# A language-model tower on one core: the embedding stage brings its neighbours by shifted transfers and hands its normalisations to ScalarE

## The chip, the cores and the metric

The kernel runs on one core of a Trainium2 chip. The core has five engines that run side by side: TensorE (PE, with its weight loads as PEld), VectorE (DVE), ScalarE (ACT), GpSimd (POOL) and SyncE (SP). They meet through semaphores, and 16 DMA engines move data for all of them. The metric is the device time of one execution in microseconds (us); 1660.85 us is the median of 3 runs of the kernel before (1658.53 to 1664.74).

## The reference

The input is 128 sequences of 128 token ids. The work is an embedding with a convolution of three taps, an attention block without softmax, and a block with softmax attention and a mixture of 64 experts. The change touches the stage that computes the first line of the three below, and the second:

```python
h = tok(x, conv_w)                       # three gathered rows per token: its own, one from each neighbour
h = h + attn(layernorm(h))               # attn(y) = y + (A v * gate) @ Wo + bo,  A = relu(q k^T / 128)^2
h = h + ffn(layernorm(h))                # softmax attention, then 64 experts, two per token

def tok(ids, conv_w):                    # table_k = conv_w[:, :, k].T,  8000 x 128
    out[b, t] = table_0[ids[b, t - 1]] + table_1[ids[b, t]] + table_2[ids[b, t + 1]]   # zero outside the sequence

def attn(y):                             # y = layernorm(h); its own norm follows inside
    normed = layernorm(y) * ln_g + ln_b
    v, gate = split(silu(normed @ Wh + bh));  z = silu(normed @ Wqk + bqk)
    q, k = z * gamma[0] + beta[0], z * gamma[1] + beta[1]
    return ((relu(q @ k.T / 128) ** 2 @ v) * gate) @ Wo + bo + y
```

## The kernel before, in words

The program has four stages, phase1 to phase4, one after the other; the diff touches phase1 alone. phase1 holds a whole sequence on the 128 partitions, token t on partition t, and works on groups of G = 4 sequences, 32 groups in all. Each engine runs its own loop over the groups, software-pipelined: in iteration i an engine does the early steps of group i and the late steps of groups before it (`on(l)` in the code means "the steps for group i - l"). The first six iterations are written out, the others run two at a time inside a hardware loop (pipelined, L55), which counts semaphores in registers.

A group goes through these steps, by the lines of the kernel before:

- POOL copies the four columns of token ids (L196) and issues four gathers (L200). Each gather brings, for 128 tokens, a row of 384 numbers, the three taps beside each other, into the tile emb (two buffers).
- PE adds the neighbours: two matmuls of the group with the constant matrices down and up (L291, L292) move the first tap one partition down and the third one up, and sum them in the PSUM bank b_conv. DVE adds the middle tap and writes h0 (L391).
- DVE takes mean and variance of h0 (L397, L401). POOL raises the variances to the power -0.5 (L215, the tile rs), for the norm of the stage and for the one inside attention.
- DVE writes n, the doubly normalised rows (L361), u, the singly normalised rows (L367), and hb = h0 + bo (L370). POOL adds u and hb into h_all (L223), the residual that later steps add to.
- PE transposes n (L241), DVE scales it to nt (L338). PE multiplies nt by the weights: z (L257), the two halves of the gate (L258, L269) and v (L284). ACT applies silu (L305, L308, L315, L319), DVE makes q and k (L349), PE their product (L265), DVE and ACT the square of its positive part (L355, L312). PE multiplies by v (L251), DVE by the gate (L344), PE by Wo (L276), and DVE adds the result to h_all (L377).

SP has one more task in phase1: per group it issues two transfers of 528 KB that fill slots, a table in DRAM for the experts, with zeros and a marker (L175). It does so after the group's neighbour matmuls, and phase1 ends when the last of these has landed and every engine is through its list.

Around the change, the order on every engine is the order of the code, and waits are explicit: `after(eng, sem, n)` waits until n steps are counted.

Of the kernel before, what the change touches and what calls it, by code (L numbers as in the profile page):

```python
# [22 lines left out]
P = 128  # L23
# [3 lines left out]
G = 4  # L27
# [80 lines left out]
def phase1(nc, s, ins):  # L108
    with ExitStack() as ctx:
        def sb(name, shape, dt=F32):  # L110
            return ctx.enter_context(nc.sbuf_tensor("a_" + name, shape, dt))

        def sem(name):
# [10 lines left out]
        down = sb("down", [P, P])  # L124
        up = sb("up", [P, P])
        zrow = sb("zrow", [P, 8, ROW])
        h0 = [sb(f"h0_{i}", [P, G, P]) for i in range(2)]
        bn = sb("bn", [P, G, 6])
        mv = [sb(f"mv{i}", [P, G, 2]) for i in range(2)]
        ve = sb("ve", [P, 2, G])  # L130
        rs = [sb(f"rs{i}", [P, 2, G]) for i in range(2)]
        u = sb("u", [P, G, P])
        hb = sb("hb", [P, G, P])
        n = [sb(f"n{i}", [P, G, P]) for i in range(2)]
        nt = [sb(f"nt{i}", [P, N]) for i in range(2)]
        z = [sb(f"z{i}", [P, N]) for i in range(2)]
        q = [sb(f"q{i}", [P, N]) for i in range(2)]
        k = [sb(f"k{i}", [P, N]) for i in range(2)]
        gate = [sb(f"gate{i}", [P, 2, N]) for i in range(2)]
# [5 lines left out]
        bank = [ctx.enter_context(nc.psum_tensor(f"a_bank{i}", [P, 512], F32)) for i in range(8)]  # L145
        b_conv, b_n, b_x, b_y, b_s, b_vt0, b_vt1, b_o = bank

        loaded, shift_made, zero_made, zeroed = sem("loaded"), sem("shift_made"), sem("zero_made"), sem("zeroed")
        idx_ready = sem("idx_ready")
        emb_in = [sem(f"emb_in{i}") for i in range(2)]  # L150
        conv_done, h0_done, bn_done, mv_done = sem("conv"), sem("h0"), sem("bn"), sem("mv")
        ve_done, rs_done, u_done, hb_done, hu_done = sem("ve"), sem("rs"), sem("u"), sem("hb"), sem("hu")
# [6 lines left out]
        PAIR0 = 3  # L159

        with nc.Block() as block:
            @block.sync
            def _(sp):
                for dst, src in ((ids[:], ins["ids"]), (wqk[:], ins["Wqk"]), (wh[:], ins["Wh"]),
                                 (wo[:], ins["Wo"].rearrange("(c p) n -> p c n", p=P)),
                                 (bv[:], ins["bh"][:, 0:2 * P].to_broadcast([P, 2 * P])),
                                 (bo[:], ins["bo"].to_broadcast([P, P]))):
                    sp.dma_start(dst, src).then_inc(loaded, 16)

                sp.wait_ge(zero_made, 2)  # L170

                with sp.Fori(0, GROUPS) as i:
                    sp.wait_ge(conv_done, i + 1)
                    for part in range(E // GROUPS):
                        sp.dma_start(ins["slot_parts"][bass.ds((i * (E // GROUPS) + part) * P, P)],  # L175
                                     zrow[:]).then_inc(zeroed, 16)
                sp.wait_ge(zeroed, 16 * E)

            @block.gpsimd
            def _(pool):  # L180
                for m in (down, up):
                    nc.gpsimd.memset(m[:], 1.0).then_inc(shift_made, 1)
                pool.wait_ge(shift_made, 2)

                for m, way in ((down, 1), (up, -1)):
                    nc.gpsimd.affine_select(out=m[:], in_=m[:], compare_op=ALU.is_equal, fill=0.0, base=way,
                                            pattern=[[-1, P]], channel_multiplier=1).then_inc(shift_made, 1)
                pool.wait_ge(loaded, 16 * LOADS)

                def body(i, pair, par, on):  # L190
                    if on(0):

                        after(pool, conv_done, i - 1)
                        after(pool, h0_done, i - 1)
                        settle(pool, s)
                        nc.gpsimd.tensor_copy(idx[par][:], ids[:, bass.ds(i * G, G)]).then_inc(idx_ready, 1)  # L196
                        pool.wait_ge(idx_ready, i + 1)
                        settle(pool, s)
                        for t in range(G):
                            nc.gpsimd.indirect_dma_start(  # L200
                                emb[par][:, t, :], None, ins["table"],
                                bass.IndirectOffsetOnAxis(ap=idx[par][:, t:t + 1], axis=0),
                                bounds_check=VOCAB - 1, oob_is_err=False).then_inc(emb_in[par], 16)
                    if on(1):
                        g, b = i - 1, 1 - par

                        pool.wait_ge(mv_done, G * g + G)
                        after(pool, n_done, g - 1)
                        settle(pool, s)
# [3 lines left out]
                        pool.wait_ge(ve_done, 2 * g + 2)  # L213
                        settle(pool, s)
                        nc.gpsimd.tensor_tensor(rs[b][:].rearrange("p a t -> p (a t)"),  # L215
                                                ve[:].rearrange("p a t -> p (a t)"), s.expo[:],
                                                ALU.pow).then_inc(rs_done, 1)
                        pool.wait_ge(rs_done, g + 1)

                        pool.wait_ge(u_done, g + 1)  # L220
                        pool.wait_ge(hb_done, g + 1)
                        settle(pool, s)
                        nc.gpsimd.tensor_tensor(s.h[:, bass.ds(g * G, G), :], u[:], hb[:],  # L223
                                                ALU.add).then_inc(hu_done, 1)

                pipelined(pool, body, 1)

            @block.tensor
            def _(pe):
                pe.wait_ge(loaded, 16 * LOADS)  # L230
                pe.wait_ge(shift_made, 4)

                def body(i, pair, par, on):
                    g, b = i - 2, par
                    w, c = i - 3, 1 - par
                    x, d = i - 4, par
                    if on(2):
# [5 lines left out]
                    if on(4):  # L243
# [10 lines left out]
                    if on(2):  # L254
# [4 lines left out]
                    if on(3):  # L259
# [7 lines left out]
                    if on(2):  # L267
                        pe.wait_ge(z_done, g + 1)
                        nc.tensor.matmul(b_x[:], wh[:, 3 * P:4 * P], nt[b][:], start=True, stop=True).then_inc(g_ps, 1)  # L269
                    if on(4):  # L270
# [8 lines left out]
                    if on(2):  # L279
# [7 lines left out]
                    if on(0):  # L287

                        pe.wait_ge(emb_in[par], pair * 16 * G + 16 * G)
                        after(pe, h0_done, i)  # L290
# [4 lines left out]
                pipelined(pe, body, 4, PAIR0)  # L295

            @block.scalar
            def _(act):
                def body(i, pair, par, on):
                    g, b = i - 2, par  # L300
                    w = i - 3
                    if on(2):
# [3 lines left out]
                        after(act, vg_done, 2 * (g - 1))  # L306
# [1136 lines left out]
```

## Time and profile before

| | us |
|---|---|
| median of 3 runs | 1660.85 (1658.53 to 1664.74) |
| the profiled execution | 1658.87 |
| its span, first to last instruction | 1657.3 |
| phase1 in it, up to the first instruction of phase2 | 455.5 |
| PE busy | 1277.3 (77%) |
| DVE busy | 941.1 (57%) |
| POOL busy | 903.4 (55%) |
| ACT busy | 760.1 (46%) |
| mean granted clock of PE | 0.909 of 2.4 GHz |

The shares of the span are means over four stages with different limits, so the stage must be read by itself: by the busy time of each engine in its stretch, by who waits for whom in it, and by the DMA queues in it. q1 is the queue of transfers that SP issues, q0 that of transfers that POOL issues; both run on the same 16 DMA engines.

### The profile page before, as it was taken

To read this page: it belongs to the slowest core of one execution; us is meant where nothing else is said; L and a number is where in the kernel's file an instruction comes from. 1 tells how busy PE (TensorE), PEld (TensorE's weight loads), DVE (VectorE), ACT (ScalarE), POOL (GpSimd) and SP (SyncE) were. 2 spreads that over 40 slices of the span, in tenths; PEclk is the share of its full clock that TensorE was granted. 3 is DMA by queue.
4 is the path that set the end of the run, shared out by engine and by line. 5 is a ranking of instruction groups with operands and counts; after the bars stand their busy time and mean duration, and the time that the engine had idled before them with its cause. 6 is when DMAs were issued, how large, how long until landed. Compare 5 with 4: busy or idle time off the path is not lost. (4 is left out here: it accounts for less than half of the span.)

```text
span 1657.3 us, 38362 instructions
## 1 busy us (share of the span) xinstructions
PE 1277.3 (77%) x11541; PEld 985.5 (59%) x11542; DVE 941.1 (57%) x2804; ACT 760.1 (46%) x1481; POOL 903.4 (55%) x1158
## 2 busy tenths in 40 slices
PE   4888888888848988988888899852797878898800
PEld 1566666666726666666666676641676666777700
DVE  2777777777735777777777687841121212222267
ACT  0222232222237777767676677630342333343345
POOL 4556665555242577767676767674343333333423
PEclk9999999999969999999999999965998889899955
DMA  4434443343210111111111101101434244435289
GB/s 127 144 133 163 140 143 135 135 151 120 72 65 2 65 54 50 49 47 40 39 37 36 36 33 60 36 33 30 141 125 156 89 159 149 132 96 168 72 281 327
DMA packets 77945, 168.60 MB, mean 102 GB/s; under 512 B 15303, under 2 KB 45814, under 8 KB 75760
## 3 DMA queue, kind: packets, MB, share of 16 engines
q1 hardware_dynamic: 53456, 118.10, 20.4%
q0 software_dynamic: 24352, 48.72, 9.7%
q8 instruction: 80, 1.31, 0.3%
q14 instruction: 57, 0.47, 0.1%
HBM read 92.00 MB, written 87.88 MB: 109 GB/s over the span
## 5 line engine op out<-in xcount | busy, mean ns | idle before, releaser
L567 POOL DMA_INDIRECT slots<-b_rows,b_sidx x256 | 255.7, 999 | 95.0 <-issue 92.3
L1293 POOL DMA_INDIRECT back<-c_yl,c_dl x101 | 98.2, 972 | 171.1 <-DVE c_yl L1253 146.4
L918 DVE TENSOR_REDUCE b_mxp<-b_s 128x16 f32<-128x2048 f32 x64 | 146.8, 2293 | 50.4 <-PE b_s L645 50.1
L200 POOL DMA_INDIRECT a_emb<-in_table,a_idx x128 | 133.8, 1045 | 59.7 <-issue 32.1
L1219 ACT ACTIVATE c_ht<-c_ph,c_b 128x128 f32<-128x128 f32 x256 | 73.0, 368 | 191.2 <-PE c_ph L1175 191.2
L1149 PE MATMUL c_ph<-c_xtl,w 128*128 128x384 f32 (+2 forms) x264 | 99.5, 533 | 27.8 <-DVE c_xtl L1244 27.3
L804 ACT ACTIVATE b_et<-b_s 128x2048 f32<-128x2048 f32 x64 | 119.2, 1862 | 3.1 <-PE b_s L660 3.0
L1293 POOL DMA_INDIRECT back<-c_y,c_d x64 | 62.1, 971 | 92.7 <-DVE c_y L1270 77.8
L1211 ACT ACTIVATE c_htl<-c_ph,c_b 128x384 f32<-128x384 f32 (+2 forms) x132 | 76.8, 587 | 73.9 <-PE c_ph L1149 70.5
L1265 DVE TENSOR_SCALAR c_xt<-c_px,vec 128x128 f32<-128x128 f32 x64 | 26.2, 410 | 145.1 <-DMA back<-c_y,c_d 79.7
L1175 PE MATMUL c_ph<-c_xt,w 128*128 128x128 f32 x512 | 79.4, 304 | 35.1 <-DVE c_xt L1265 29.8
L319 ACT ACTIVATE a_v<-a_vpre 128x512 f32<-128x512 f32 x64 | 37.7, 630 | 128.1 <-DVE a_vpre L383 128.1
L223 POOL TENSOR_TENSOR h_all<-a_u,a_hb 128x512 f32 (+1 forms) x32 | 40.7, 1273 | 102.1 <-DVE a_hb L370 102.1
L645 PE MATMUL b_s<-b_kp,b_q 32*128 32x256 f32 x1024 | 78.4, 422 | 22.9 <-issue 13.7
L841 ACT ACTIVATE b_kp<-b_x,b_side 128x512 f32<-128x512 f32 x64 | 46.3, 773 | 105.4 <-PE b_x L753 105.4
L1175 PEld LDWEIGHTS c_ph<-c_xt,w 128*128 128x128 f32 x512 | 70.9, 215 | 38.9 <-DVE c_xt L1265 30.8
L305 ACT ACTIVATE a_z<-a_bank,vec 128x512 f32<-128x512 f32 x32 | 22.0, 687 | 153.3 <-PE a_bank L257 153.3
L1149 PEld LDWEIGHTS c_ph<-c_xtl,w 128*128 128x128 f32 x264 | 50.6, 210 | 68.2 <-DVE c_xtl L1244 33.1
L257 PE MATMUL a_bank<-a_nt,a_wqk 128*128 128x512 f32 x64 | 41.4, 734 | 57.6 <-DVE a_nt L338 57.6
L660 PE MATMUL b_s<-b_qa,b_kp 32*128 32x128 f32 x2048 | 76.3, 286 | 10.4 <-DVE b_mxp L918 10.2
L660 PEld LDWEIGHTS b_s<-b_qa,b_kp 32*128 32x128 f32 x2048 | 64.1, 189 | 25.2 <-DVE b_mxp L918 23.0
L1186 PE MATMUL c_py<-w,c_ht 128*128 128x128 f32 x512 | 73.1, 290 | 1.0 <-DVE c_y L1270 1.0
(177 smaller groups left out, 3387.2 us busy)
## 6 DMA issues: line engine op xcount, KB each, us to landing
w<-in_w SPq DMA_DIRECT2D x64, 576.0 KB
slots<-a_zrow SPq DMA_DIRECT2D x64, 528.0 KB, 3.4
back<-b_zeros SPq DMA_DIRECT2D x16, 1024.0 KB, 4.1
d_got<-back SPq DMA_DIRECT2D x32, 512.0 KB, 6.0
out<-d_res POOLq DMA_DIRECT2D x32, 256.0 KB, 5.5
c_x<-slots SPq DMA_DIRECT2D x64, 66.0 KB
slots<-b_rows,b_sidx POOLq DMA_INDIRECT x256, 2.3
c_xl<-slots SPq DMA_DIRECT2D x16, 198.0 KB, 4.2
```

What stands on the lines that cost most here:

```text
L200: nc.gpsimd.indirect_dma_start(emb[par][:, t, :], None, ins["table"], bass.IndirectOffsetOnAxis(ap=idx[par][:, t:t + 1], axis=0), bounds_c ...
L567: nc_g.indirect_dma_start(ins["slots"], bass.IndirectOffsetOnAxis(ap=sidx[d8 % 2][:, 2 * t + kk:2 * t + kk + 1], axis=0), rows[d8][:, t, k ...
L645: last = nc.tensor.matmul(p_s[:, pair_cols(r4, half)], q[c][lane4, t * P:(t + 1) * P], kp[c][lane4, :, t * P:(t + 1) * P], start=True, sto ...
L660: last = nc.tensor.matmul(p_s[:, at:at + P], kp[buf][lane4, eo, t * P:(t + 1) * P], qa[h][lane4, 2 * half + eo, :], start=True, stop=True)
L804: nc.scalar.activation(et[h][:].rearrange("p a k n -> p (a k n)"), p_s[:], ACT.Exp).then_inc(ex_done, 1)
L918: V.tensor_reduce(mxp[:, 16:16 + 4 * P].rearrange("p (k r z) -> p r k z", k=4, z=32)[:, :, :, 0], p_s[:].rearrange("p (r k j) -> p r k j", ...
L1149: nc.tensor.matmul(p_h[ch][:, 0:n * P], w12[b1_][:, ch * P:(ch + 1) * P], xtl[:, first * P:(first + n) * P], start=True, stop=True).then_i ...
L1175: last = nc.tensor.matmul(p_h[b1_ % 2][:, ch * P:(ch + 1) * P], w12[b1_][:, ch * P:(ch + 1) * P], xt0[:], start=True, stop=True)
L1186: last = nc.tensor.matmul(p_y[:, 0:P], ht0[b2_ % 2][:, ch, :], w12[b2_][:, FF + ch * P:FF + (ch + 1) * P], start=(ch == 0), stop=(ch == FC ...
L1211: nc.scalar.activation(htl[:, ch, first * P:(first + n) * P], p_h[ch][:, 0:n * P], ACT.Gelu_apprx_tanh, bias=b1[:, bass.ds(e * FC + ch, 1) ...
L1219: nc.scalar.activation(ht0[b % 2][:, ch, :], p_h[b % 2][:, ch * P:(ch + 1) * P], ACT.Gelu_apprx_tanh, bias=b1[:, bass.ds(e * FC + ch, 1)]) ...
L1293: nc.gpsimd.indirect_dma_start(ins["back"], bass.IndirectOffsetOnAxis(ap=index, axis=0), rows, None, bounds_check=2 * TOKENS - 1, oob_is_e ...
```

## The change

Within phase1:

- The neighbour matmuls on PE, the matrices down and up and the bank b_conv go. Instead SP issues, per group, two transfers from SBUF to SBUF: rows 0 to 126 of the first tap of emb to rows 1 to 127 of a tile prev, and rows 1 to 127 of the third tap to rows 0 to 126 of a tile next. The rows that no transfer writes were set to zero once, by POOL. The two stand in SP's list ahead of the group's two zero fills, and wait until the group's gathers have landed and until the group two before has used the tile. DVE makes h0 with two additions in place of one.
- The gathers take their indices from ids directly (no copy), emb has three buffers and gate three. POOL's order in an iteration turns round: first the powers for group i - 2, then the gathers of group i. POOL computes besides -mean, -mean times both powers, and 1 + the first power.
- n and the residual move to ACT, four activations each per group, with scale and bias per partition: n = rs1 * h0 - mean * rs1, and h_all = (1 + rs0) * h0 - mean * rs0. POOL's addition into h_all, and u and hb on DVE, go. DVE adds bo to h_all in a step of its own.
- One iteration more lies between the gather and the end of a group (a lag of 5 in place of 4), and every iteration is written out; there is no hardware loop and no count in registers in phase1.

```diff
-        idx = [sb(f"idx{i}", [P, G], I32) for i in range(2)]
-        emb = [sb(f"emb{i}", [P, G, TAPS * P]) for i in range(2)]
+        emb = [sb(f"emb{i}", [P, G, TAPS * P]) for i in range(3)]
+        prev, next_ = two("prev", [P, G, P]), two("next", [P, G, P])
...
+        def every_group(body):
+            for i in range(GROUPS + LAG):
+                body(i, lambda l, i=i: 0 <= i - l < GROUPS)
...
-                with sp.Fori(0, GROUPS) as i:
-                    sp.wait_ge(conv_done, i + 1)
+                for i in range(GROUPS):
+                    sp.wait_ge(emb_in[i % 3], 16 * G * (i // 3 + 1))
+                    after(sp, h0_done, i - 1)
+                    sp.dma_start(prev[i % 2][1:P], emb[i % 3][0:P - 1, :, 0:P]).then_inc(shifted[i % 2], 16)
+                    sp.dma_start(next_[i % 2][0:P - 1], emb[i % 3][1:P, :, 2 * P:3 * P]).then_inc(shifted[i % 2], 16)
                     for part in range(E // GROUPS):
...
+                    if on(2):
+                        m, b = i - 2, i % 2
+
+                        pool.wait_ge(mv_done, G * m + G)
...
+                    if on(0):
+
+                        after(pool, h0_done, i - 2)
+                        for t in range(G):
+                            nc.gpsimd.indirect_dma_start(
+                                emb[i % 3][:, t, :], None, ins["table"],
...
-                        nc.tensor.matmul(b_conv[:], down[:], emb[par][:, :, 0:P], start=True, stop=False)
-                        nc.tensor.matmul(b_conv[:], up[:], emb[par][:, :, 2 * P:3 * P], start=False,
-                                         stop=True).then_inc(conv_done, 1)
...
+                        act.wait_ge(rs_done, 2 * m + 2)
+                        after(act, nt_ps, m - 1)
+                        for t in range(G):
+                            last = nc.scalar.activation(n[a][:, t, :], h0[a][:, t, :], ACT.Identity,
+                                                        bias=rs[a][:, MR1, t:t + 1], scale=rs[a][:, RS1, t:t + 1])
...
+                        for t in range(G):
+                            last = nc.scalar.activation(s.h[:, m * G + t, :], h0[a][:, t, :], ACT.Identity,
+                                                        bias=rs[a][:, MR0, t:t + 1], scale=rs[a][:, ONE_RS0, t:t + 1])
+                        last.then_inc(hu_done, 1)
...
+                        dve.wait_ge(emb_in[k1 % 3], 16 * G * (k1 // 3 + 1))
+                        dve.wait_ge(shifted[a], 32 * (k1 // 2 + 1))
+                        after(dve, n_done, k1 - 1)
+                        after(dve, hu_done, k1 - 1)
+                        V.tensor_tensor(h0[a][:], prev[a][:], emb[k1 % 3][:, :, P:2 * P], ALU.add).then_inc(half_done, 1)
+                        dve.wait_ge(half_done, k1 + 1)
+                        V.tensor_tensor(h0[a][:], h0[a][:], next_[a][:], ALU.add).then_inc(h0_done, 1)
```

What SP issues in phase1, before, from the last load of constants (a_bo) on. The seven rows behind it are one hardware loop, which runs once per group:

```order
L168 DMA a_bo<-in_bo 128x128
L172 UNCONDITIONAL_BRANCH [waits a_zero_made]
L172 ISA
L175 ISA [waits a_conv]
L175 DMA slots<-a_zrow 128x1056
L175 ISA
L175 DMA slots<-a_zrow 128x1056
L172 REGISTER_ALU
L172 COMPARE_AND_BRANCH
```

And now, groups 0 to 2, the others alike (a_emb_in and a_h0 count landed gathers and finished h0):

```order
L173 DMA a_bo<-in_bo 128x128
L180 DMA a_prev0<-a_emb0 127x4x128 [waits a_emb_in0,a_zero_made,a_edges]
L181 DMA a_next0<-a_emb0 127x4x128
L184 DMA slots<-a_zrow 128x1056 x2
L180 DMA a_prev1<-a_emb1 127x4x128 [waits a_emb_in1]
L181 DMA a_next1<-a_emb1 127x4x128
L184 DMA slots<-a_zrow 128x1056 x2
L180 DMA a_prev0<-a_emb2 127x4x128 [waits a_h0,a_emb_in2]
L181 DMA a_next0<-a_emb2 127x4x128
```

Each group's two zero fills now stand behind two transfers of 127 rows, each row in four pieces of 128 numbers, and the next group's transfers stand behind the fills.

On POOL, one group in the middle of phase1, before (from the residual of one group to that of the next):

```order
L223 TENSOR_TENSOR h_all<-a_u,a_hb 128x512 [waits a_hb,a_rs,a_u]
L196 COPY a_idx<-a_ids 128x4 [waits a_conv,a_h0]
L200 DMA a_emb<-in_table,a_idx 128x384 [waits a_idx_ready]
L200 DMA a_emb<-in_table,a_idx 128x384 x3
L210 TENSOR_SCALAR a_ve<-a_mv 128x4 [waits a_mv]
L211 TENSOR_SCALAR a_ve<-a_mv 128x4
L215 TENSOR_TENSOR a_rs<-a_ve,expo 128x8 [waits a_ve]
L223 TENSOR_TENSOR h_all<-a_u,a_hb 128x512 [waits a_hb,a_rs,a_u]
```

And now (x7 are gathers of the first groups, issued together):

```order
L219 DMA a_emb<-in_table,a_ids 128x384 x7
L202 ISA
L202 TENSOR_SCALAR a_ve<-a_mv 128x4 [waits a_mv]
L203 TENSOR_SCALAR a_ve<-a_mv 128x4
L205 TENSOR_SCALAR a_nm<-a_mv 128x4
L207 TENSOR_TENSOR a_rs<-a_ve,expo 128x8 [waits a_ve]
L211 TENSOR_TENSOR a_rs<-a_rs,a_nm 128x8 [waits a_pow]
L214 TENSOR_SCALAR a_rs<-a_rs 128x4
L219 DMA a_emb<-in_table,a_ids 128x384 x4
```

The wait for DVE's u and hb in the middle of POOL's list is gone, and the gathers now stand behind the powers of the group two before them, that is, behind that group's h0.

## Rows read from the trace of the kernel before

**Rows 1.** Busy time (times) by engine in phase1: its middle, and its drain.

```profile
core 0: us, PE busy (x) PEld busy (x) DVE busy (x) ACT busy (x) POOL busy (x), PEclk, DMA share, GB/s
100.00:400.00 300.00, 262.10 (x1424) 194.02 (x1422) 227.98 (x611) 85.94 (x138) 177.22 (x206) 0.98 0.41 140
...
426.40:455.50 29.10, 26.08 (x179) 22.10 (x177) 20.04 (x42) 8.22 (x14) 3.36 (x4) 1.00 0.10 38
```

**Rows 2.** Waits in the middle of phase1: total us, times, longest us.

```profile
POOL h_all L223 <- DVE a_hb L370: 72.4, 23, 3.4
...
DVE a_n L361 <- POOL a_rs L215: 31.3, 20, 1.9
```

**Rows 3.** Timeline of POOL, one group: start us, length us, operation [idle before].

```profile
212.70 1.27 POOL L223 TENSOR_TENSOR h_all<-a_u,a_hb 128x512 f32 x1 [3.12 <-DVE a_hb L370]
...
214.98 1.16 POOL L200 DMA_INDIRECT a_emb<-in_table,a_idx  x1 [0.89 <-POOL a_idx L196]
...
219.05 1.00 POOL L200 DMA_INDIRECT a_emb<-in_table,a_idx  x1 [0.30 <-issue]
...
220.96 1.68 POOL L215 TENSOR_TENSOR a_rs<-a_ve,expo 128x8 f32<-128x8 f32 x1 [0.18 <-POOL a_ve L211]
225.77 1.27 POOL L223 TENSOR_TENSOR h_all<-a_u,a_hb 128x512 f32 x1 [3.13 <-DVE a_hb L370]
```

**Rows 4.** The tile emb: h0's addition, ns and first to last start; landing of gathers.

```profile
L391 DVE TENSOR_TENSOR a_h<-a_bank,a_emb x32: 675/678/692, 21.3 to 425.7; 128x512 f32<-128x512 f32 x32
...
DMA to landing us min/median/max: 3.0/3.2/5.3
```

**Rows 5.** Timeline of PE, the first neighbour matmul.

```profile
17.45 2.05 PE L291 MATMUL a_bank<-a_emb,a_down 128*128 128x512 f32 x2 [17.45 <-DMA a_emb<-in_table,a_idx]
```

**Rows 6.** Timeline of SP, the first instruction of phase2.

```profile
455.52 0.34 SPq L515 DMA_DIRECT2D b_wq<-in_wq  x1
```

**Rows 7.** DMA queues, 100 to 400 us: packets, MB, share; an issue.

```profile
q0 software_dynamic: 5813, 17.85, 20.6%
q1 hardware_dynamic: 6430, 24.19, 20.5%
...
slots<-a_zrow SPq DMA_DIRECT2D x46, 528.0 KB, 3.1
```

**Rows 8.** DMA queue q1, 1580 to 1640 us (phase4).

```profile
q1 hardware_dynamic: 14573, 14.48, 71.3%
```

**Rows 9.** DMA queue q1, 455.4 to 458 us (first loads of phase2).

```profile
q1 hardware_dynamic: 426, 0.19, 27.3%
...
b_wq<-in_wq SPq DMA_DIRECT2D x1, 64.0 KB, 1.9
```

**Rows 10.** Timeline of PE and DVE, from one z to the next.

```profile
217.74 1.12 PE L257 MATMUL a_bank<-a_nt,a_wqk 128*128 128x512 f32 x2 [1.78 <-DVE a_nt L338]
...
223.09 1.89 PE L284 MATMUL a_bank<-a_wh,a_nt 128*128 128x256 f32 x8
...
227.13 0.68 DVE L391 TENSOR_TENSOR a_h<-a_bank,a_emb 128x512 f32<-128x512 f32 x1
228.06 0.87 DVE L397 BATCH_NORM_STATS2 a_bn<-a_h 128x6 f32<-128x128 f32 x4 [0.25 <-DVE a_h L391]
...
229.27 0.81 DVE L338 TENSOR_SCALAR a_nt<-a_bank,vec 128x512 f32<-128x512 f32 x1
...
230.21 1.12 PE L257 MATMUL a_bank<-a_nt,a_wqk 128*128 128x512 f32 x2 [1.29 <-DVE a_nt L338]
```

**Rows 11.** Busy time and granted clock in two groups, columns as in Rows 1.

```profile
191.10:204.80 13.70, 12.76 (x63) 9.03 (x63) 10.10 (x28) 3.77 (x6) 8.34 (x10) 0.88 0.33 106
204.80:217.70 12.90, 11.16 (x62) 8.33 (x62) 10.04 (x28) 3.75 (x6) 7.68 (x9) 1.00 0.47 167
```

**Rows 12.** One activation with scale and bias per partition: ns, phase2.

```profile
L854 ACT ACTIVATE b_nn<-h_all,b_rs x128: 477/490/498, 468.9 to 1040.4; 128x128 f32 x80, 128x128 f32<-128x128 f32 x48
```

More of the change, by code:

```diff
@@ L111, in sb, with two @@
             return ctx.enter_context(nc.sbuf_tensor("a_" + name, shape, dt))
+        def two(name, shape, dt=F32):
+            return [sb(f"{name}{i}", shape, dt) for i in range(2)]
         def sem(name):
@@ L123, in phase1 @@
         bo = sb("bo", [P, P])
-        down = sb("down", [P, P])
-        up = sb("up", [P, P])
         zrow = sb("zrow", [P, 8, ROW])
-        h0 = [sb(f"h0_{i}", [P, G, P]) for i in range(2)]
+        h0 = two("h0_", [P, G, P])
         bn = sb("bn", [P, G, 6])
-        mv = [sb(f"mv{i}", [P, G, 2]) for i in range(2)]
+        mv = two("mv", [P, G, 2])
         ve = sb("ve", [P, 2, G])
[L131 to L139, printed above, removed]
+        nm = sb("nm", [P, G])
+        rs = two("rs", [P, 5, G])
+        n = two("n", [P, G, P])
+        nt, z, q, k = (two(x, [P, N]) for x in ("nt", "z", "q", "k"))
+        gate = [sb(f"gate{i}", [P, 2, N]) for i in range(3)]
         vpre = sb("vpre", [P, G, 2 * P])
@@ L144, in phase1 @@
         vg = sb("vg", [P, 2, N])
[L145 to L152, printed above, removed]
+        bank = [ctx.enter_context(nc.psum_tensor(f"a_bank{i}", [P, 512], F32)) for i in range(7)]
+        b_n, b_x, b_y, b_s, b_vt0, b_vt1, b_o = bank
+        loaded, edges, zero_made, zeroed = sem("loaded"), sem("edges"), sem("zero_made"), sem("zeroed")
+        emb_in = [sem(f"emb_in{i}") for i in range(3)]
+        shifted = [sem(f"shifted{i}") for i in range(2)]
+        half_done, h0_done, bn_done, mv_done = sem("half"), sem("h0"), sem("bn"), sem("mv")
+        ve_done, pow_done, rs_done, hu_done, hb_done = sem("ve"), sem("pow"), sem("rs"), sem("hu"), sem("hb")
         n_done, nt_ps, nt_done = sem("n"), sem("nt_ps"), sem("nt")
@@ L158, in phase1, with seqs @@
         LOADS = 6
-        PAIR0 = 3
+        LAG = 5
+        RS0, RS1, MR0, MR1, ONE_RS0 = range(5)
+        def every_group(body):
+            for i in range(GROUPS + LAG):
+                body(i, lambda l, i=i: 0 <= i - l < GROUPS)
+        def seqs(k):
+            return s.h[:, k * G:(k + 1) * G, :]
         with nc.Block() as block:
@@ L180, in _, with body @@
             def _(pool):
[L181 to L187, printed above, removed]
-                pool.wait_ge(loaded, 16 * LOADS)
[L190 to L209, printed above, removed]
+                for b in range(2):
+                    nc.gpsimd.memset(prev[b][:], 0.0).then_inc(edges, 1)
+                    nc.gpsimd.memset(next_[b][:], 0.0).then_inc(edges, 1)
+                pool.wait_ge(loaded, 16 * LOADS)
+                def body(i, on):
+                    if on(2):
+                        m, b = i - 2, i % 2
+                        pool.wait_ge(mv_done, G * m + G)
+                        after(pool, n_done, m - 1)
+                        after(pool, hu_done, m - 1)
+                        after(pool, rs_done, 2 * m)
                         nc.gpsimd.tensor_scalar(ve[:, 0, :], mv[b][:, :, 1], EPS, None, ALU.add).then_inc(ve_done, 1)
@@ L230, in _, with body @@
                 pe.wait_ge(loaded, 16 * LOADS)
[L231 to L237, printed above, removed]
+                def body(i, on):
+                    g, b = i - 3, (i - 3) % 2
+                    w, c = i - 4, (i - 4) % 2
+                    x, d = i - 5, (i - 5) % 2
+                    if on(3):
                         pe.wait_ge(n_done, g + 1)
@@ L305, in body @@
                         nc.scalar.activation(z[b][:], b_x[:], ACT.Silu, bias=s.vec[:, C_BQK:C_BQK + 1]).then_inc(z_done, 1)
-                        after(act, vg_done, 2 * (g - 1))
+                        after(act, vg_done, 2 * (g - 2))
                         act.wait_ge(g_ps, 2 * g + 1)
-                        nc.scalar.activation(gate[b][:, 0, :], b_y[:], ACT.Silu, bias=s.vec[:, C_BG0:C_BG0 + 1]).then_inc(g_done, 1)
-                    if on(3):
+                        nc.scalar.activation(gate[g % 3][:, 0, :], b_y[:], ACT.Silu, bias=s.vec[:, C_BG0:C_BG0 + 1]).then_inc(g_done, 1)
+                    if on(4):
                         act.wait_ge(r_done, w + 1)
@@ L312, in body @@
                         nc.scalar.activation(at[:], r[:], ACT.Square).then_inc(at_done, 1)
+                    if on(3):
+                        act.wait_ge(g_ps, 2 * g + 2)
+                        nc.scalar.activation(gate[g % 3][:, 1, :], b_x[:], ACT.Silu, bias=s.vec[:, C_BG1:C_BG1 + 1]).then_inc(g_done, 1)
                     if on(2):
[L314 to L315 removed]
+                        act.wait_ge(rs_done, 2 * m + 2)
[3 more added lines that the diff above has]
+                                                        bias=rs[a][:, MR1, t:t + 1], scale=rs[a][:, RS1, t:t + 1])
+                        last.then_inc(n_done, 1)
+                    if on(3):
                         after(act, vt_ps, 2 * (g - 1))
@@ L372, in body @@
[L372 to L379 removed]
+                        V.tensor_scalar(r[:], b_s[:], 0.0, 1.0 / P, ALU.max, ALU.mult).then_inc(r_done, 1)
```

145 lines of the change are left out of this document (63 added, 82 removed).

## Prediction

> **What bounds phase1 now.** I read the busy times of the stage first, since the change touches nothing else. In its middle no engine is full: PE works 262.1 of 300 us, DVE 228.0, POOL 177.2, ACT 85.9, and the 16 DMA engines 0.41 of the time [rows 1]. So the pace comes from a ring of waits. The waits name it: POOL stands 72.4 us, in 23 groups, for hb from DVE before it may add the residual, and DVE stands 31.3 us for the powers from POOL [rows 2]. The timeline of POOL shows the ring for one group: residual at 212.70, four gathers from 214.98 to 220.05, powers until 222.64, then the wait of 3.13 us, and the next residual at 225.77 [rows 3]. h0 is added at 21.3 for the first group and at 425.7 for the last, so a group takes 404.4 / 31 = 13.05 us [rows 4]. The first neighbour matmul starts at 17.45, when the first gathers have landed [rows 5], and phase2 begins at 455.52 [rows 6], 29.1 us behind the last h0 [rows 1].
>
> **What the change takes away.** The ring goes: POOL's residual and its wait leave, and so do n and u on DVE. POOL then has, per group, its powers with three more operations of four or eight numbers (about 3.3 us, the 2.5 us seen plus these) and its gathers (5.1 us) [rows 3]. ACT had 85.9 / 23 = 3.7 us per group [rows 1] and gets eight activations of 0.49 us [rows 12], at most 3.9 us: 7.7 of 13 us, hidden. PE loses two matmuls of 512 columns. What remains is the ring of PE and DVE. In [rows 10] a z starts at 217.74 and the last product with v ends at 224.98, 7.24 us later. From there DVE has, now, one half of the bias addition and a first addition (0.68 us each, as one operation of this size [rows 4]), with waits of about 0.2 us at each end and 0.25 us between dependent operations. From the second addition to nt are 2.14 us (227.13 to 229.27), and 0.94 more to the next z. Sum: 7.24 + 0.2 + 0.68 + 0.68 + 0.25 + 2.14 + 0.94 = 12.1 us. By the engines alone phase1 would gain 32 times 0.95 us, some 30 us. The straight-line code matters only on this ring, and I put nothing on it beside these waits.
>
> **What it adds, and where it goes.** Per group SP now issues two transfers of 127 rows with four pieces of 512 B each, 508 pieces. The trace has no transfer like it: every transfer of before that I found moves 128 rows, 8 for each of 16 DMA engines. 127 is a prime number; it can't be cut into 2 to 16 equal parts of whole rows. So either an uneven split exists, or one DMA engine carries all 508 pieces. No row decides this.
>
> The price of a piece on one DMA engine comes from the queues. In phase4 q1 has 14573 packets of 994 B on average in 60 us at a share of 71.3%: 0.713 x 16 x 60 us / 14573 = 47 ns each [rows 8]. In the middle of phase1 it has 6430 of 3762 B in 300 us at 20.5%: 153 ns [rows 7]. The line through the two gives 28.5 ns at 512 B. The first loads of phase2 are packets of 446 B on average: 0.273 x 16 x 2.6 us / 426 = 26.7 ns [rows 9], which agrees. Bounds: not under the pure rate of the long packets, 153 / 3762 x 512 = 20.8 ns, and not over the 47 ns of a packet of twice the size. I take 28.5, between the two nearest rows.
>
> Spread over 16 engines, the two transfers cost 2 x 508 x 28.5 ns / 16 = 1.8 us of all engines per group. With 5.4 us for the gathers and the zero fills (20.6% + 20.5% of 300 us, over 23 groups [rows 7]) that is 7.2 us of 12, and hidden. On one engine a transfer takes 508 x 28.5 ns = 14.5 us, the pair 29.0 us, and this engine still has its sixteenth of gathers and fills, 5.4 us: 34.3 us per group, against 12.1 for all else. This is the end I take, for the prime number.
>
> The Trainium skill, page "DMA: Bandwidth & Descriptors", section "Why a DMA increments its semaphore by 16 and not by 1", has a rule for it: a transfer uses the largest number of engines up to 16 that divides the slowest dimension on both sides, and 127 partitions give 1; on SP's queue these are the lowest-numbered engines, so both transfers would share the same one. By that rule the sum is the one above; no run so far shows it. The same page, section "Why small descriptors are slow (HBM only)", says that transfers from SBUF to SBUF do not pay for small pieces. By that the price would be the pure rate of long packets, and the time the low end below; the 26.7 ns row is of loads from DRAM, and does not speak to it.
>
> **The sum.** Is that engine ever idle for want of an issue? The transfers of group i wait for its gathers and for h0 of group i - 2. Once the transfers of i - 2 have landed, h0 takes about 1.6 us, mean and variance 1.3 (228.06 to 229.27 [rows 10]), the powers 3.3, the gathers 5.1 and 3.2 to land [rows 4]: 14.5 us, while those of i - 1 take 29. So they are queued in time, and the engine runs through. The attention steps of a group, 12 us, lie beneath as well; PE will be idle two thirds of the time, and its granted clock at the lower of its two levels does not matter there. The fills stand in the same queue and are counted in the 5.4.
>
> Phase1 then ends at: first gathers landed 17.5 us, 31 groups of 34.3 = 1063, the last pair 29.0, its landing 1.9 (the issue to landing of a small load [rows 9]), h0 1.6, and the drain of 29.1 as before: 1142 us, against 455.5. That is 687 us more. The profiled execution took 1658.87 us, 2 us under the median of 1660.85; 1658.87 + 687 = 2346 us. With 20.8 ns a group takes 26.5 us: 17.5 + 822 + 21.1 + 32.6 = 893, that is 437 more, 2096 us. With 47 ns a group takes 53.2: 1747, 1291 more, 2950 us.
>
> **Rivals.** *The transfers are spread, or cut unevenly over most engines.* Then the ring of PE and DVE sets the pace at 12.1 us, and the time is 1659 - 30 = 1629 us. For it: every transfer seen so far is spread. Against: the prime. It has a limit of its own: PE's wait between the product with v of one group and z of the next grows beyond the 1.3 to 1.8 us seen now (the idle time before z in [rows 10]), since the neighbour matmuls that filled a part of it are gone. In a group with the granted clock at half (0.88 in the mean from 191.1 to 204.8) PE works 12.76 instead of 11.16 us [rows 11]; the old ring hid that, the new one would not. If six in ten groups lose 1.6 us, the gain is gone. This is the rival on the other side: faster as long as fewer groups run so; with a third of them, 1646 us.
>
> *The two transfers of a group run on two different engines.* Then the pair takes 14.5 us, a group 19.9: 17.5 + 617 + 14.5 + 32.6 = 682, 226 more, 1885 us. For it: nothing in the trace binds two transfers to one engine. Against: nothing in it spreads them either, and one queue that numbers its engines would start both at the same one.
>
> **How the numbers follow.** One engine for both: 0.87, 2346 us, between 2096 and 2650 (the upper end at a price half way to 47 ns, 37.8 ns or 43.8 us per group). Two engines: 0.04. Spread: 0.09, of which 0.06 faster, 0.02 within 0.5% and 0.01 slower by the clock. About 0.5%, 8 us, is what a measurement of this kernel can tell from no change. So faster 0.06, same 0.02, slower 0.92. The range 2096 to 2650 leaves out the spread and the two-engine cases, 0.13, and some 0.06 for a price above 37.8 ns.
>
> **What would show it.** On the page after: q1 with 32512 more packets of 512 B (64 x 508), and the times from issue to landing of prev and next over 14 us, against 3.1 for the fills before. h0 about 34 us apart; DVE waiting for the transfers of next in every group, 20 us each; PE, ACT and POOL idle behind it; the mean DMA share of the stage near 7.2 / 34, about 0.2, although one engine is full. PEclk in the slices of phase1 near half. If prev and next land in 3 to 5 us, the one-engine term is wrong and the rest must be read by the ring of PE and DVE. If a group takes 20 us, the two run side by side. If a group takes 27 or 40 us, the mechanism holds and the price of a piece is wrong.

## The result, and the profile after

The changed kernel takes 2283.31 us (median of 4 runs, 2279.03 to 2293.39) against 1662.8 for the kernel before on the same chip: a ratio of 1.3734, with a 95% interval from 1.3666 to 1.3803. Forecast were 2346 us, between 2096 and 2650. The profiled execution took 2293.39 us, with a span of 2291.8.

The stage first. The columns are those of [rows 1]; the stretch is the middle of phase1, now 800 us of it:

```profile
200.00:1000.00 800.00, 291.40 (x1450) 217.03 (x1450) 226.64 (x500) 172.94 (x350) 174.86 (x250) 0.66 0.24 75
1047.80:1079.20 31.40, 27.75 (x168) 22.71 (x168) 18.69 (x35) 11.39 (x21) 2.71 (x6) 0.88 0.00 1
```

Every engine that was busy half the time or more is now idle for most of it: PE 291 of 800 us where it had 262 of 300, DVE 227. The mean share of the DMA engines fell from 0.41 to 0.24. Nothing here looks full, and still a group takes 2.5 times as long, as the distance of the h0 below shows. The waits say for what (total us, times, longest, as in [rows 2]):

```profile
POOL a_ve L202 <- DVE a_mv L395: 591.0, 25, 23.9
ACT a_z L296 <- PE a_bank L254: 549.8, 25, 22.7
...
PE a_bank L254 <- DVE a_nt L344: 514.7, 25, 21.3
DVE a_h L385 <- DMA a_next<-a_emb: 467.9, 25, 19.5
```

Read it backwards: POOL waits for DVE's mean and variance, ACT for PE, PE for DVE's nt, and DVE, which stands at the end of every one of these, waits 19 us in each group for a transfer, the second neighbour tile. Where h0 is added, 32 times, from first to last start (the line that [rows 4] has for before):

```profile
L385 DVE TENSOR_TENSOR a_h<-a_prev,a_emb x32: 691/692/693, 48.4 to 1046.3; 128x512 f32<-128x512 f32 x32
```

(1046.3 - 48.4) / 31 = 32.19 us per group, against 13.05. The queues in the same 800 us, as in [rows 7], and then SP's own list, two groups of it (start us, length us, issue):

```profile
q1 hardware_dynamic: 32403, 39.92, 15.3%
q0 software_dynamic: 6400, 19.67, 8.6%
...
slots<-a_zrow SPq DMA_DIRECT2D x51, 528.0 KB, 17.8
```

```profile
593.64 0.67 SPq L180 DMA_DIRECT2D a_prev<-a_emb  x1
594.36 16.46 SPq L181 DMA_DIRECT2D a_next<-a_emb  x1
610.86 15.01 SPq L184 DMA_DIRECT2D slots<-a_zrow  x2
625.98 0.67 SPq L180 DMA_DIRECT2D a_prev<-a_emb  x1
626.69 15.96 SPq L181 DMA_DIRECT2D a_next<-a_emb  x1
```

A zero fill now lands 17.8 us after its issue where it took 3.1. On SP the issue of the first transfer takes 0.67 us, that of the second 16 us, and the two fills 15: 0.67 + 16.46 + 15.01 = 32.14 us, nearly the whole period (593.64 to 625.98). The second transfer has no semaphore to wait for in SP's list; its issue itself lasts that long.

One stretch of the changed kernel has nothing but pieces of the two transfers in flight, from 614 to 622 us:

```profile
DMA packets 296, 0.15 MB, mean 19 GB/s; under 512 B 1, under 2 KB 296, under 8 KB 296
q1 hardware_dynamic: 296, 0.15, 7.8%
```

That is one piece of 512 B every 27.0 ns.

Phase2 begins at 1079.23 us, against 455.52 in [rows 6]:

```profile
1079.23 0.34 SPq L509 DMA_DIRECT2D b_wq<-in_wq  x1
```

So phase1 took 623.7 us more. The profiled executions differ by 634.5 us; the 10.8 us left lie in stages that the change does not touch. These took 1202 us before and 1213 here, and in the kernels below, whose code there is the same, between 1194 and 1211 us.

### The profile page after: what moved, and what is told of

Same layout as the page of the kernel before. It is cut to its first block and busy times, and to the rows that moved or that the text cites. A ratio compares the mean times of both kernels' runs of the same rounds, so it can differ in the third digit from the quotient of the medians.

```text
span 2291.8 us, 37060 instructions
## 1 busy us (share of the span) xinstructions
PE 1287.2 (56%) x11413; PEld 999.4 (44%) x11414; DVE 909.9 (40%) x2580; ACT 862.3 (38%) x1738; POOL 876.2 (38%) x1190
## 5 line engine op out<-in xcount | busy, mean ns | idle before, releaser
L254 PE MATMUL a_bank<-a_nt,a_wqk 128*128 128x512 f32 x64 | 65.3, 1123 | 645.8 <-DVE a_nt L344 645.8
L202 POOL TENSOR_SCALAR a_ve<-a_mv 128x4 f32<-128x4 f32 x32 | 7.5, 233 | 767.6 <-DVE a_mv L395 767.6
L254 PEld LDWEIGHTS a_bank<-a_nt,a_wqk 128*128 128x128 f32 x64 | 15.8, 307 | 652.0 <-DVE a_nt L344 652.0
L385 DVE TENSOR_TENSOR a_h<-a_prev,a_emb 128x512 f32<-128x512 f32 x32 | 22.1, 692 | 636.0 <-DMA a_next<-a_emb 636.0
L219 POOL DMA_INDIRECT a_emb<-in_table,a_ids x128 | 135.8, 1061 | 46.0 <-issue 41.4
## 6 DMA issues: line engine op xcount, KB each, us to landing
slots<-a_zrow SPq DMA_DIRECT2D x64, 528.0 KB, 11.8
```

The costliest lines, as they stand in the source:

```text
L219: nc.gpsimd.indirect_dma_start(emb[i % 3][:, t, :], None, ins["table"], bass.IndirectOffsetOnAxis(ap=ids[:, i * G + t:i * G + t + 1], axis=0),
L254: nc.tensor.matmul(b_x[:], wqk[:], nt[b][:], start=True, stop=True).then_inc(z_ps, 1)
```

## The experiments

The theory: a transfer runs on as many DMA engines, up to 16, as divide its row count, so 127 rows run on one. From the changed kernel alone three other readings were left: copies from SBUF to SBUF are slow whatever their shape, the shift by one partition makes them slow, or SP's queue does. In what follows "per group" is the distance of the first and last h0, divided by 31. The kernels e2, e3, e4, e5 and e7 ran once each; the others have 4 to 6 runs, and their ratios are against the kernel before on the same chip.

### Rows: 112 + 15, 128, 122, and one transfer in place of two

```diff
 # e1_split
-  sp.dma_start(prev[i % 2][1:P], emb[i % 3][0:P - 1, :, 0:P])...
-  sp.dma_start(next_[i % 2][0:P - 1], emb[i % 3][1:P, :, 2 * P:3 * P])...
+  for lo, hi in ((0, 112), (112, P - 1)):
+      sp.dma_start(prev[i % 2][lo + 1:hi + 1], emb[i % 3][lo:hi, :, 0:P])...
+      sp.dma_start(next_[i % 2][lo:hi], emb[i % 3][lo + 1:hi + 1, :, 2 * P:3 * P])...
 # e2_rows128
+  sp.dma_start(prev[i % 2][:], emb[i % 3][:, :, 0:P])...
+  sp.dma_start(next_[i % 2][:], emb[i % 3][:, :, 2 * P:3 * P])...
 # e3_rows122
+  sp.dma_start(prev[i % 2][1:123], emb[i % 3][0:122, :, 0:P])...
+  sp.dma_start(next_[i % 2][0:122], emb[i % 3][1:123, :, 2 * P:3 * P])...
 # e4_prev_only
-  sp.dma_start(next_[i % 2][0:P - 1], emb[i % 3][1:P, :, 2 * P:3 * P])...
```

Expected of the split (e1_split):

> Each transfer of 127 rows is cut into one of 112 and one of 15 rows; the output is the reference's. My theory (a transfer runs on as many engines, up to 16, as divide its row count): 112 rows go to 16 engines and 15 rows to 15, the pair costs about 1.8 us of all engines and is hidden; the ring of PE and DVE sets 12.1 us per group, 1629 us in all, up to 1650 if a part of the groups runs at the lower clock. Rival (copies from SBUF to SBUF are slow, whatever the row count): the same bytes take the same time, 32 us per group, 2280 us.

Expected of 128 rows (e2_rows128):

> Both transfers copy all 128 rows without the shift by one partition (the neighbours are replaced by the token itself, which changes h0). My theory: 128 rows run on 16 engines, about 12.1 us per group, 1629 to 1650 us. Rival (copies from SBUF to SBUF are slow): 32 us per group, 2280 us. Rival (the shift by one partition is slow, since source and destination rows lie apart): this one becomes fast and the one split in 112 and 15 rows stays slow.

Expected of 122 rows (e3_rows122):

> The transfers bring 122 rows in place of 127 (the last neighbours of each sequence are left out). My theory: 122 is divided by 2 and by no other number up to 16, so two engines share 976 pieces: 488 x 26.4 ns = 12.9 us, with 5.4 us for gathers and fills 18.3 us per group, 1836 us. Rival (every row count that is no multiple of 16 goes to one engine): 976 x 26.4 + 5.4 = 31.2 us per group, 2250 us. Rival (only a prime is bad, else all 16): 1629 to 1650 us.

Expected of one transfer (e4_prev_only):

> Only the transfer to prev is issued; next stays zero (the neighbour on one side is left out). My theory (both transfers queue on one engine): 13.4 + 5.4 = 18.8 us per group, 1852 us. Rival (each of the two has an engine of its own, and a piece takes twice as long): 32 us per group as with both, 2280 us.

Where h0 is added in the four, in this order:

```profile
L386 DVE TENSOR_TENSOR a_h<-a_prev,a_emb x32: 681/683/693, 23.9 to 372.1; 128x512 f32<-128x512 f32 x32
```

```profile
L385 DVE TENSOR_TENSOR a_h<-a_prev,a_emb x32: 680/682/693, 22.4 to 366.9; 128x512 f32<-128x512 f32 x32
```

```profile
L385 DVE TENSOR_TENSOR a_h<-a_prev,a_emb x32: 691/692/694, 34.2 to 594.2; 128x512 f32<-128x512 f32 x32
```

```profile
L384 DVE TENSOR_TENSOR a_h<-a_prev,a_emb x32: 691/693/693, 34.6 to 606.3; 128x512 f32<-128x512 f32 x32
```

| | per group, us | time, us |
|---|---|---|
| changed kernel, 127 rows, two transfers | 32.19 | 2283.31 |
| e3_rows122 | 18.06 (18.3 expected) | 1830.51 (1836 expected) |
| e4_prev_only | 18.44 (18.8 expected) | 1851.59 (1852 expected) |
| e2_rows128 | 11.11 (12.1 expected) | 1592.7 (1629 to 1650 expected) |
| e1_split | 11.23 (12.1 expected) | 1608.55 (1629 to 1650 expected), ratio 0.9659 (0.9635 to 0.9684) |

The split moves the same bytes by the same shift through the same queue, and the group falls from 32.19 to 11.23 us. So neither the copy from SBUF to SBUF nor the shift is slow; the row count is. 122 rows, 4% less to move, take 44% less time per group: that is two engines, and it excludes that every count that is no multiple of 16 goes to one. With 122 rows the pieces also move at twice the pace when nothing else is in flight, 38 GB/s against 19 (e3_rows122, 309 to 313 us):

```profile
DMA packets 296, 0.15 MB, mean 38 GB/s; under 512 B 0, under 2 KB 296, under 8 KB 296
```

The totals of q1 on the pages count the engines another way. In this order before, the changed kernel, e3_rows122 and e1_split:

```profile
q1 hardware_dynamic: 53456, 118.10, 20.4%
q1 hardware_dynamic: 86032, 134.74, 17.7%
q1 hardware_dynamic: 84816, 134.09, 21.9%
q1 hardware_dynamic: 87952, 134.75, 25.5%
```

The last three have 32576, 31360 and 34496 packets more than the first, which is 64 x (508 + 1), 64 x (488 + 2) and 64 x (508 + 31). Beside its pieces a transfer leaves 1, 2, or for the pair of 112 and 15 rows 31 packets, one for each engine that the theory gives it (31 = 16 + 15); that these are one per engine is read from this fit.

One transfer in place of two saves 32.19 - 18.44 = 13.75 us, so the two do stand on the same engine, one behind the other; a piece costs 13.75 / 508 = 27.1 ns, and what is left of that engine's work per group is 18.44 - 13.75 = 4.7 us of gathers and fills. With these, 122 rows give 488 x 27.1 ns + 4.7 = 17.9 us, and 18.06 was measured. The pace read directly, 27.0 ns, is the same. The rule of the Trainium skill that the prediction weighed (page "DMA: Bandwidth & Descriptors", section "Why a DMA increments its semaphore by 16 and not by 1") agrees with all five rows.

### Half a piece: what the 27.1 ns are

```diff
-  sp.dma_start(prev[i % 2][1:P], emb[i % 3][0:P - 1, :, 0:P])...
+  sp.dma_start(prev[i % 2][1:P, :, 0:64], emb[i % 3][0:P - 1, :, 0:64])...
```

and next alike. Expected:

> Both transfers of 127 rows bring only the first 64 of 128 columns of each neighbour (the rest of the neighbours is left out): as many pieces, 1016 per group, of 256 B in place of 512 B. From the changed kernel (32.19 us per group) and the one with prev alone (18.44 us) a transfer costs 13.75 us, 27.1 ns per piece, and the rest of that engine's work 4.7 us per group. By the line of the prediction (0.038 ns per byte and a fixed part) a piece of 256 B costs 17.3 ns: 22.3 us per group. By bytes alone 13.6 ns: 18.5 us. By pieces alone: 32.2 us.

```profile
L385 DVE TENSOR_TENSOR a_h<-a_prev,a_emb x32: 691/692/694, 37.0 to 698.3; 128x512 f32<-128x512 f32 x32
```

That is 21.33 us per group (1935.44 us): (21.33 - 4.7) / 1016 = 16.4 ns per piece of 256 B. Between 256 and 512 B the price grows by 0.042 ns per byte, which leaves 5.7 ns that do not depend on size, if the line through these two holds. Bytes alone (18.5 us per group) and pieces alone (32.2) are excluded. The prediction's line grows by 0.038 ns per byte; from 27.1 ns down this gives the 17.3 ns expected, while the line itself has 18.7 ns at 256 B.

### The same transfers from POOL's queue

```diff
+  if on(1):                                  # POOL, at the start of its turn
+      pool.wait_ge(emb_in[k1 % 3], 16 * G * (k1 // 3 + 1))
+      after(pool, h0_done, k1 - 1)
+      pool.dma_start(prev[k1 % 2][1:P], emb[k1 % 3][0:P - 1, :, 0:P])...
+      pool.dma_start(next_[k1 % 2][0:P - 1], emb[k1 % 3][1:P, :, 2 * P:3 * P])...
-  sp.dma_start(prev[i % 2][1:P], ...) ; sp.dma_start(next_[i % 2][0:P - 1], ...)
```

Expected:

> The same two transfers of 127 rows, issued by POOL (queue q0) in place of SP, at the start of POOL's turn. If the row count alone sets the number of engines, the group stays at 32 us, 2280 us. If that holds for SP's queue only, the transfers spread: 11.2 us per group and perhaps 1 to 2 more for POOL's issues, 1610 to 1660 us.

```profile
L390 DVE TENSOR_TENSOR a_h<-a_prev,a_emb x32: 691/692/694, 52.4 to 1294.6; 128x512 f32<-128x512 f32 x32
```

```profile
a_prev<-a_emb POOLq DMA_DIRECT2D x7, 254.0 KB, 19.0
a_next<-a_emb POOLq DMA_DIRECT2D x7, 254.0 KB, 27.5
```

```profile
612.89 1.29 POOL L224 DMA_INDIRECT a_emb<-in_table,a_ids  x1 [19.99 <-issue]
...
620.51 4.63 POOL L198 DMA_DIRECT2D a_prev<-a_emb  x1 [2.41 <-DMA a_emb<-in_table,a_ids]
625.14 4.59 POOL L199 DMA_DIRECT2D a_next<-a_emb  x1
```

```profile
612.42 0.69 DVE L390 TENSOR_TENSOR a_h<-a_prev,a_emb 128x512 f32<-128x512 f32 x1 [26.76 <-DMA a_next<-a_emb]
```

It is slower still: 40.07 us per group, 2531.8 us, and neither expected time came. The second transfer lands 27.5 us after its issue, so POOL's queue does not spread it either. (Both transfers raise the same semaphore, so the 19.0 us of the first need not be its own landing.) But the two do not share an engine here. From 642 to 646 us, with both in flight, the queue moves 38 GB/s, and from 648.2 to 651.2, with the second alone, 19:

```profile
DMA packets 40, 0.15 MB, mean 38 GB/s; under 512 B 3, under 2 KB 3, under 8 KB 40
DMA packets 38, 0.06 MB, mean 19 GB/s; under 512 B 24, under 2 KB 24, under 8 KB 38
```

That is twice the pace of the one engine above, and then once: each transfer has one engine of its own. (The trace's packets of 4 KB, 8 pieces each, say the same: they come in two series, each 216 ns apart, and the first series ends at 646.9 us.) Still the group is 8 us longer than with SP's queue. POOL spends 4.6 us on each issue, and the first gather behind the transfers stands 19.99 us in which it waits for nothing that the profile shows; it starts at 612.89 us, half a microsecond after DVE's wait for the landing of next is over. So gathers and transfers take turns: 7.6 us from the first gather to the first issue (612.89 to 620.51), then 4.6 us for that issue and 27.5 from the second to its landing, 39.7 of the 40.07 us. What holds the gather back was not tested.

### What the other parts of the change are worth

e8_neighbours_pe is the changed kernel with the neighbours on PE again, as before (down, up, b_conv, one addition), at the end of PE's turn, and without the transfers:

```diff
+  nc.tensor.matmul(b_conv[:], down[:], emb[k1 % 3][:, :, 0:P], start=True, stop=False)
+  nc.tensor.matmul(b_conv[:], up[:], emb[k1 % 3][:, :, 2 * P:3 * P], start=False, stop=True)...
-  sp.dma_start(prev[i % 2][1:P], ...) ; sp.dma_start(next_[i % 2][0:P - 1], ...)
```

Expected:

> The changed kernel with its neighbours back on PE (the two matmuls with down and up, b_conv, one addition for h0) and no transfers: what the other parts of the change are worth. The output is the reference's. My theory (ring of PE and DVE): with the transfers cut in 112 and 15 rows the second addition started 1.36 us behind the end of the product with v; the neighbour matmuls end about 1.9 us behind it, so a group takes 11.23 + 0.6 = 11.8 us, 1627 us. Rival (moving the neighbours off PE is what gains, the rest nothing): 13.05 us per group, 1661 us.

```profile
L394 DVE TENSOR_TENSOR a_h<-a_bank,a_emb x32: 690/691/692, 20.9 to 378.9; 128x512 f32<-128x512 f32 x32
```

11.55 us per group and 1617.91 us, ratio 0.9726 (0.9692 to 0.976). Expected were 11.8 us and 1627. So ScalarE's part, POOL's new order, the third buffers, the straight-line code and whatever else the change has (one more such thing is named below) gain 45 us together; none of them was run alone. The transfers, cut so that they spread, add 9 us to this; as the change has them, they cost 665. In the split kernel the ring of PE and DVE looks like this (start, length; [rows 10] has the same steps before):

```profile
206.82 1.12 PE L255 MATMUL a_bank<-a_nt,a_wqk 128*128 128x512 f32 x2 [1.77 <-DVE a_nt L345]
...
212.17 1.89 PE L282 MATMUL a_bank<-a_wh,a_nt 128*128 128x256 f32 x8
...
214.10 0.69 DVE L376 TENSOR_TENSOR a_vpre<-a_bank,a_bv 128x512 f32<-128x512 f32 x1 [0.17 <-PE a_bank L282]
...
214.71 0.68 DVE L386 TENSOR_TENSOR a_h<-a_prev,a_emb 128x512 f32<-128x512 f32 x1
...
215.43 0.69 DVE L388 TENSOR_TENSOR a_h<-a_h,a_next 128x512 f32<-128x512 f32 x1
216.15 0.87 DVE L393 BATCH_NORM_STATS2 a_bn<-a_h 128x6 f32<-128x128 f32 x4
...
217.22 0.78 DVE L345 TENSOR_SCALAR a_nt<-a_bank,vec 128x512 f32<-128x512 f32 x1
...
218.06 1.12 PE L255 MATMUL a_bank<-a_nt,a_wqk 128*128 128x512 f32 x2 [1.77 <-DVE a_nt L345]
```

From z to the end of the product with v it is 7.24 us, as before. But the steps behind it start 0.03 to 0.06 us after the one they need, where [rows 10] has gaps: 2.14 us from h0's addition to nt are 1.79 here, and z follows nt's start after 0.84 in place of 0.94. With the smaller gaps around the two additions that makes the ring 11.24 and not 12.1 us.

### A faster kernel

Three steps on top of the split, none of which changes what is computed: DVE's block of h0, mean and variance behind the product with the gate (e9); besides, POOL's gathers ahead of its powers (e10); besides, DVE's r ahead of q and k (e11).

```diff
 # e9: in DVE's turn, block moved
   V.tensor_tensor(vg[:, ch, :], ...)
+  if on(1): h0, bn_stats, bn_aggr
   V.tensor_scalar(dst[b][:], z[b][:], ...)          # q, k
   ...
   V.tensor_tensor(vpre..., ...)
-  if on(1): h0, bn_stats, bn_aggr
 # e10: in POOL's turn
+  if on(0): gathers of group i
   if on(2): powers of group i - 2
-  if on(0): gathers of group i
 # e11: in DVE's turn
+  V.tensor_scalar(r[:], b_s[:], ...)
   V.tensor_scalar(dst[b][:], z[b][:], ...)          # q, k
-  V.tensor_scalar(r[:], b_s[:], ...)
```

Expected of the first step:

> The transfers cut in 112 and 15 rows, and DVE's block of h0, mean and variance moved from its end of turn to behind the product with the gate, where DVE waits for z. The output is the reference's. My theory (the ring v, bias, h0, variance, nt, z sets 11.23 us): nt follows the bias addition at once, PE's gap before z goes, 9.7 to 10.2 us per group, 1561 to 1577 us. Rival (then the ring h0, powers, gathers, transfers, h0 two groups later decides, some 20.5 us for two groups): 10.3 us or more, and with late landings no gain, 1608 us.

Measured: 1612.02 us, ratio 0.9698 (0.9676 to 0.972), against 1608.55 for the split. The theory failed and the rival held. The waits of DVE and PE, 100 to 350 us:

```profile
DVE a_h L358 <- DMA a_next<-a_emb: 21.8, 13, 2.8
PE a_bank L282 <- ACT a_gate L307: 21.8, 13, 2.8
```

```profile
L358 DVE TENSOR_TENSOR a_h<-a_prev,a_emb x32: 680/692/694, 23.9 to 366.5; 128x512 f32<-128x512 f32 x32
```

```profile
220.26 1.02 PE L255 MATMUL a_bank<-a_nt,a_wqk 128*128 128x512 f32 x2
```

PE's gap before z is gone (no idle time stands behind the last row), and h0 now waits for its transfers, in 13 groups of these 250 us: 11.05 us per group, 22.1 for the two groups that lie between an h0 and the one whose gathers wait for its variance. This gave the next step. Expected of the gathers ahead:

> As the last one (transfers cut in 112 and 15 rows, h0 behind the product with the gate), and on POOL the gathers of a group ahead of the powers. The output is the reference's. My theory now (there the ring h0, powers, gathers, transfers, h0 two groups later took 21.8 us, so 11.05 us per group): with the gathers ahead of the powers they need only a free buffer, the ring is cut, and PE's work sets 9.7 to 10.2 us per group: 1612 - 30 = 1580 us. Rival (16 DMA engines at 0.69 already, landings late however early the gathers go): no better than 11 us per group, 1612 us.

Expected of r ahead:

> The same, and on DVE the step r (positive part of q k) ahead of q and k, which only the next group's turn needs. The output is the reference's. If PE's second product with v waits for ACT's gate behind r, some 0.3 us per group are won, 10 us: 1570 us. Rival: r is not late once h0 is in time, and it is the same as without this, within 0.5%.

```profile
L358 DVE TENSOR_TENSOR a_h<-a_prev,a_emb x32: 680/681/694, 24.3 to 329.7; 128x512 f32<-128x512 f32 x32
```

```profile
L358 DVE TENSOR_TENSOR a_h<-a_prev,a_emb x32: 684/693/694, 24.5 to 310.2; 128x512 f32<-128x512 f32 x32
```

```profile
100.00:300.00 200.00, 200.00 (x1264) 161.56 (x1263) 190.03 (x429) 150.09 (x305) 163.25 (x217) 1.00 0.86 262
```

The second step gives 9.85 us per group (9.7 to 10.2 expected) and 1570.28 us (1580 expected), ratio 0.9448 (0.942 to 0.9475); the third 9.22 us and 1553.8 us, ratio 0.934 (0.9314 to 0.9366). From 100 to 300 us PE is busy 200.00 of 200 us at a granted clock of 1.00 (2.4 GHz): it is now the bound, with DVE at 190 us and the DMA engines at 0.86 close behind. r ahead was worth 0.63 us per group, twice the 0.3 expected (the time expected was 1570).

## Why the prediction was right, and by how much

The mechanism was the forecast's, step by step:

- The transfers sit on one DMA engine: shown by the row counts 127, 122, 128 and 112 + 15, and by the pace of the pieces, 19 GB/s with 127 rows and 38 with 122. The prime number was the argument, and it was enough; the trace of before held no row for it. The sign "q1 with 32512 more packets" came as 32576.
- Both on the same one, in series: shown by e4_prev_only. The rival of two engines (1885 us) fell with it.
- DVE's wait: 20 us per group were expected. It was 636.0 us in all; without the 44.0 before the first h0 that is 19.1 us for each of the 31 others.

```profile
48.45 0.69 DVE L385 TENSOR_TENSOR a_h<-a_prev,a_emb 128x512 f32<-128x512 f32 x1 [44.04 <-DMA a_next<-a_emb]
```

- First h0: the terms give 17.5 + 29.0 + 1.9 = 48.4 us, and the trace has 48.4. To the digit that is luck: at 27.1 ns the pieces take 27.5 us and not 29.0, and gathers that these terms leave out run between them (183 pieces from 20 to 26 us, where 222 fit).
- The granted clock of PE fell as expected, to a mean of 0.66 (near half was forecast), and cost nothing: PE waited 514.7 of the 800 us for nt.
- The sum was 63 us too high for phase1 (1142 us against 1079.2), in the size of two terms: 28.5 ns per piece against 27.1, and 5.4 us of gathers and fills on that engine against 4.7. Together 34.3 against 32.19 us per group, 65 us over 31 groups. The drain was 31.4 us (1047.8 to 1079.2) against 29.1, in the other direction. The whole time is 63 us below the forecast by the median, and 53 by the profiled execution, whose other stages took 11 us longer than before.
- How the price was taken is weaker than its result. Share x 16 x time / packets adds up the time that each packet is in flight. In the 8 us above, with one engine at work, it gives 0.078 x 16 x 8 us / 296 = 33.7 ns for pieces that follow each other every 27.0: the times of packets on one engine overlap, and 7.8% is more than one engine in 16. Priced in this way, the pieces of the changed kernel itself come out 25% too dear, so that 28.5 came so near is partly luck. The row of 446-B packets (26.7 ns, [rows 9]) has the nearer number, but for packets 66 B shorter; at 0.042 ns per byte it would be 29.5 at 512 B. The low end, the pure rate of long packets (20.8 ns), was not reached. The mean DMA share of the stage (0.2 expected, 0.24 measured) has the same overlap in it.
- "They are queued in time, and the engine runs through" has the right end and the wrong picture. SP can't run ahead: it stands inside the issue for 16 us, so much of the backlog is in SP's list and not behind it. What ends such an issue was not tested. The period is the engine's work all the same: 1016 pieces at 27.0 ns and 4.7 us of gathers and fills are 32.1 us.
- The rival "spread" was priced at 12.1 us per group and 1629 us; the split shows 11.23 and 1608.55. The term that failed there is "I put nothing on it beside these waits": the small gaps between DVE's steps shrink, 0.9 us per group. The straight-line code is only a part of the reason. The kernel before has its first six iterations written out as well, and one group there has these steps:

```profile
69.27 0.68 DVE L391 TENSOR_TENSOR a_h<-a_bank,a_emb 128x512 f32<-128x512 f32 x1
70.12 0.87 DVE L397 BATCH_NORM_STATS2 a_bn<-a_h 128x6 f32<-128x128 f32 x4 [0.17 <-DVE a_h L391]
71.25 0.81 DVE L338 TENSOR_SCALAR a_nt<-a_bank,vec 128x512 f32<-128x512 f32 x1
```

From h0's addition to nt are 1.98 us, between the 2.14 of the group of the loop in [rows 10] and the 1.79 of the split kernel. Of these 0.35 us the loop accounts for 0.16 (and for more in every second group, where 0.5 us stand before nt that the sum does not have: `DVE a_nt L338 <- issue: 5.9, 11, 0.6`, 100 to 400 us). The other 0.19 go with something that the description of the change leaves out: it also drops instructions of DVE that do nothing but raise a semaphore, one behind h0 and one ahead of each of the four bn_aggr (and others on POOL):

```diff
                         after(dve, mv_done, G * i)
-                        settle(dve, s)
                         for t in range(G):
...
                             dve.wait_ge(bn_done, G * i + t + 1)
-                            settle(dve, s)
```

That these are the rest was not run by itself. The limit of this rival, the lower clock, did not come into play: from 100 to 400 us the split kernel has a mean granted clock of 0.99.

## What to carry to other kernels

Look at the row count of a transfer before its bytes: one row less, 127 in place of 128, took a group from 11.11 to 32.19 us, and a cut into 112 and 15 rows gave it all back. A stage in which no engine and no DMA share looked busy, and whose SP issues lasted 16 us, had a single full DMA engine, which a mean over 16 hid. And test the parts of a change apart: here the other parts, worth 45 us together, stood behind one that cost 665.

## What the runs showed of the hardware that was not expected

- An issue on SP is not always short: 0.33 us for the fills of before, 13.1 to 16.9 us for the second transfer of 127 rows (the line below, in ns). The fills behind it in SP's list issue slowly as well, 15 us for two, and land 17.8 us after their issue in place of 3.1.

```profile
L181 SPq DMA_DIRECT2D a_next<-a_emb x32: 13119/16064/16886, 17.9 to 1013.9; - x32
```

- From POOL's queue a transfer of 127 rows has one engine too, but the two had an engine each (38 GB/s against 19). POOL spends 4.6 us on each issue, and its next gather started 20 us later, when the second had landed.
- On one DMA engine a piece costs 5.7 ns and 0.042 ns per byte (from 256 and 512 B, SBUF to SBUF); the line that the prediction drew through packets of 1 to 4 KB between DRAM and SBUF has 8.9 ns and 0.038.
- The share of a DMA engine's time can pass that of one engine: one engine's pieces alone gave 7.8% of 16 engines, where 6.25% would be one.
